# Product-key attention: keys kept channel-major and scaled by spread denominators, values alone transposed

**Profile.** How to read it: one execution, slowest core, us unless ns; L and a number is a source line. 1 busy time by engine, 2 the same in 40 slices (tenths; PEclk the granted TensorE clock), 3 DMA queues, 4 the chain that set the end, 5 groups by cost and what they waited for, 6 DMA issues and landing times. The chain is left out here.

```text
span 9817.6 us, 168484 instructions
## 1 busy us (share of the span) xinstructions
PE 9032.9 (92%) x62410; PEld 5326.6 (54%) x62410; DVE 5117.5 (52%) x13004; ACT 4389.2 (45%) x8749; POOL 1285.6 (13%) x1700
## 2 busy tenths in 40 slices
PE   6999999999999998758788759999999999999998
PEld 4555545555544365434564645666666666666665
DVE  2233222222233365545335977777777777777764
ACT  2222222222223275534443645555555555555554
POOL 1111111111100022401000220111111111111110
PEclk7788999999999999859997879999999999999998
DMA  6677797888856502301000014444444444444442
GB/s 167 166 193 197 193 258 208 231 230 211 229 141 164 143 2 50 64 14 37 16 2 5 3 33 111 112 110 109 108 109 109 109 109 108 108 108 108 109 118 63
DMA packets 783514, 1144.95 MB, mean 117 GB/s; under 512 B 132868, under 2 KB 558456, under 8 KB 758872
## 3 DMA queue, kind: packets, MB, share of 16 engines
q1 hardware_dynamic: 731640, 956.00, 39.2%
q0 software_dynamic: 51072, 178.29, 4.9%
HBM read 783.42 MB, written 199.49 MB: 100 GB/s over the span
## 5 line engine op out<-in xcount | busy, mean ns | idle before, releaser
L2771 PE MATMUL pk_kv<-pk_wt,pk_table 128*128 128x384 f32 x8192 | 2978.7, 485 | 0.0
L3164 DVE SCALAR_TENSOR_TENSOR pk_wt<-pk_sc,pk_ex 128x768 f32<-128x768 f32 x2048 | 1956.3, 956 | 1090.6 <-ACT pk_ex L2937 1076.1
L2937 ACT ACTIVATE pk_ex<-pk_sc,pk_shift 128x768 f32<-128x768 f32 x2048 | 1835.1, 900 | 1097.8 <-PE pk_sc L2759 1097.7
L2771 PEld LDWEIGHTS pk_kv<-pk_wt,pk_table 128*128 128x128 f32 x8192 | 1493.2, 189 | 686.1
L657 ACT ACTIVATE ft_vtmp<-ft_pa,ft_conv_b 128x512 f32<-128x512 f32 x512 | 352.3, 688 | 1928.7 <-PE ft_pa L545 1928.7
L538 PE MATMUL ft_pa<-ft_img,ft_conv_w 96*32 96x504 f32 (+1 forms) x9216 | 1118.3, 621 | 1.5 <-DMA ft_img<-ft_acts_scratch 1.5
L2759 PE MATMUL pk_sc<-pk_stack,pk_sel 96*128 96x384 bf16 x4096 | 1008.1, 327 | 1.4 <-DVE pk_wt L3164 1.3
L769 DVE SCALAR_TENSOR_TENSOR ft_anew<-ft_vtmp 128x512 f32<-128x512 f32 x512 | 354.6, 693 | 864.3 <-ACT ft_vtmp L657 817.7
L2759 PEld LDWEIGHTS pk_sc<-pk_stack,pk_sel 96*128 96x128 bf16 x4096 | 376.2, 99 | 576.5 <-issue 313.2
L538 PEld LDWEIGHTS ft_pa<-ft_img,ft_conv_w 96*32 96x32 f32 x9216 | 269.2, 113 | 618.3 <-issue 546.0
L545 PE MATMUL ft_pa<-ft_inv_w,ft_zt 128*128 128x256 f32 x2048 | 601.7, 419 | 0.0
(11 more groups left out here) (480 smaller groups left out, 12334.5 us busy)
## 6 DMA issues: line engine op xcount, KB each, us to landing
ft_img<-ft_acts_scratch SPq DMA_DIRECT2D x1152, 256.0 KB
pk_table<-in_pk_table_dram SPq DMA_DIRECT2D x128, 2048.0 KB, 9.6
pk_stack<-pk_piece SPq DMA_DIRECT2D x3072, 48.0 KB, 2.2
ft_acts_scratch<-ft_anew POOLq DMA_DIRECT2D x192, 512.0 KB, 7.3
ft_img<-in_x_dram SPq DMA_DIRECT2D x128, 432.0 KB
ft_lines_scratch<-ft_y POOLq DMA_DIRECT2D x200, 256.0 KB, 6.2
ft_y<-ft_lines_scratch SPq DMA_DIRECT2D x400, 128.0 KB, 6.4
f_share<-f_share_scratch SPq DMA_DIRECT2D x32, 768.0 KB, 7.8
```

The costliest lines, as they stand in the source:

```text
L2771: mm = pe.matmul(KV[u][:, 0:TG], table[:, u, 2 * c + k, :], wt[:, g % 3, k, :], start=(c == 0 and k == 0), stop=(c == STEPS - 1 and k == 1))
L2937: act.activation(ex[:, g % 2], SC[g % 2][:, :, 0:TG], ACT.Exp, bias=shift[:]).then_inc(ex_ready, 1)
L3164: dve.scalar_tensor_tensor(wt[:, g % 3], SC[g % 2][:, :, 0:TG], 0.0, ex[:, g % 2], ALU.is_ge, ALU.mult).then_inc(wt_ready, 1)
```

**Starting point.**

- time, median of 3: 9822.56 us (9800.98 to 9827.01)
- profiled execution, its own time: 9819.42 us
- its span in the profile: 9817.6 us
- PE busy: 9032.9 us (92%)
- DVE busy: 5117.5 us (52%)
- ACT busy: 4389.2 us (45%)
- POOL busy: 1285.6 us (13%)
- table products, L2771, x8192: 2978.7 us, mean 485 ns
- weighting, L3164, x2048: 1956.3 us, mean 956 ns

**Task.**

```python
kv_scores, indices = _pk(x, Wq_pk, pk_keys)     # top 16 of 4,096 per token and head, softmax of the scores
ind = indices + offsets[None, None, :, None]
k = jnp.einsum('bnhk,bnhkd->bnhd', kv_scores, keys_table[ind])
v = jnp.einsum('bnhk,bnhkd->bnhd', kv_scores, values_table[ind])
sim = jnp.einsum('bihd,bjhd->bhij', q, k)
sim = jnp.where(causal, sim, neg)
attn = jax.nn.softmax(sim, axis=-1)
out = jnp.einsum('bhij,bjhd->bhid', attn, v)
out = out.transpose(0, 2, 1, 3).reshape(b, n, HEADS * DIM)
return out @ Wo
```

**Modification.** The bank of a head holds 64 key and 64 value channels. VectorE now multiplies the key half where it lies, channel-major, by the reciprocal denominators of the 384 tokens, into `keys_t`, from which the attention scores read directly. For this the denominators are also stored head-major in DRAM (a transposed store with elements of 4 bytes), and one row per head is loaded to all 128 partitions (`spread_rden`). ScalarE copies only the value half, TensorE turns only that (64 partitions, 64 columns), and VectorE multiplies it as before. `att_key`, `keep_att_key` and the tiles `ktok` and `kt` are gone. In odd heads the table has its two halves swapped, so that keys come out on the partitions on which the queries of that head lie.

```diff
@@ sync
                 sp.dma_start(rden_scratch[m, 128 * b:128 * b + 128, :], rdb[:, B % 2]).then_inc(rd_out[B % 2], 16)
+                sp.dma_start(rden_rows[m, :, 128 * b:128 * b + 128].rearrange("h t -> t h"), rdb[:, B % 2],
+                             allow_slow_non_contiguous=True).then_inc(rd_out[B % 2], 16)
...
+            def spread_rden(a):
+                if a >= 2:
+                    sp.wait_ge(keys_ready, a - 1)
+                sp.dma_start(rden_all[:, a % 2], rden_rows[a // HEADS, a % HEADS:a % HEADS + 1, :].to_broadcast([128, TG])
+                             ).then_inc(rden_all_in[a % 2], 16)
...
             for b in range(BLOCKS):
                 keep_rden(0, b)
+            spread_rden(0)
             move(0)
...
+                        if a + 1 < HEADS * NG:
+                            spread_rden(a + 1)
@@ tensor
                     if a >= 2:
                         pe.wait_ge(kvs_ready, a - 1)
+                        pe.wait_ge(keys_ready, a - 1)
...
                 for s in range(G):
-                    mm = pe.transpose(X[0:T, 128 * s:128 * s + 128], kvs[:, a % 2, T * s:T * s + T], ident[:])
+                    mm = pe.transpose(X[0:T, E * s:E * s + E], kvs[value_rows(a), a % 2, T * s:T * s + T],
+                                      ident[value_rows(a), value_rows(a)])
                 mm.then_inc(kvt_done, 1)
...
-            def att_key(k):
-                take("x", kt_ready, k + 1)
-                pe.wait_ge(kvn_ready, HEADS * (k // G + 1))
-                for j in range(4):
-                    mm = pe.transpose(X[:, T * j:T * j + T], ktok[:, k // G % 2, k % G, 128 * j:128 * j + 128],
-                                      ident[0:T, 0:T])
-                mm.then_inc(kt_done, 1)
-
             def att_scores(k):
                 pe.wait_ge(q_ready, k + 1)
-                pe.wait_ge(kt_ready, k + 1)
+                pe.wait_ge(keys_ready, HEADS * (k // G + 1))
...
-                if c == 5 and n >= 1:
-                    att_key(k)
@@ scalar
-                act.activation(kvs[:, a % 2], KV[a % 2][:, 0:TG], ACT.Copy).then_inc(kvs_ready, 1)
+                act.activation(kvs[value_rows(a), a % 2], KV[a % 2][value_rows(a), 0:TG], ACT.Copy).then_inc(kvs_ready, 1)
...
-                if c == 7 and n >= 1:
-                    keep_att_key(k)
@@ vector
+            def normal_keys(a):
+                m, h, rows = a // HEADS, a % HEADS, key_rows(a)
+                dve.wait_ge(kv_step, STEPS * (a + 1))
+                dve.wait_ge(rden_all_in[a % 2], 16 * (a // 2 + 1))
+                if h == 0 and m >= 2:
+                    dve.wait_ge(o_done, G * (m - 1))
+                dve.tensor_tensor(keys_t[rows, m % 2, h // 2, :], KV[a % 2][rows, 0:TG], rden_all[rows, a % 2, :], ALU.mult
+                                  ).then_inc(keys_ready, 1)
...
-                kv = X[0:T, :].rearrange("t (s f) -> t s f", s=G)
-                dve.tensor_tensor(ktok[:, m % 2, :, 64 * h:64 * h + 64], kv[:, :, 0:E], r, ALU.mult)
-                dve.tensor_tensor(v[:, m % 2, :, 64 * h:64 * h + 64], kv[:, :, E:2 * E], r, ALU.mult).then_inc(kvn_ready, 1)
+                now = X[0:T, 0:G * E].rearrange("t (s e) -> t s e", s=G)
+                dve.tensor_tensor(v[:, m % 2, :, 64 * h:64 * h + 64], now, r, ALU.mult).then_inc(kvn_ready, 1)
...
+                if c == 2 and a >= 1:
+                    normal_keys(a - 1)
                 if c == 4 and a >= 1:
                     normal_kv(a - 1)
...
+                if c == 18:
+                    normal_keys(a)
                 if c == 20:
                     normal_kv(a)
```

More of the change, by code:

```diff
@@ L2570, in build_product_keys @@
         rden_scratch = nc.dram_tensor("pk_rden_scratch", [NG, TG, HEADS], F32).ap()
+        rden_rows = nc.dram_tensor("pk_rden_rows", [NG, HEADS, TG], F32).ap()
         ident = sb("ident", [128, 128])
@@ L2595, in build_product_keys @@
         kvs = sb("kvs", [128, 2, TG])
-        ktok, v = sb("ktok", [T, 2, G, 512]), sb("v", [T, 2, G, 512])
-        qt, kt = sb("qt", [128, 4, T]), sb("kt", [128, 4, T])
+        keys_t, v = sb("keys_t", [128, 2, 4, TG]), sb("v", [T, 2, G, 512])
+        rden_all = sb("rden_all", [128, 2, TG])
+        qt = sb("qt", [128, 4, T])
         p, pt, ot = sb("p", [T, 2, 4, T]), sb("pt", [T, 2, 4, T]), sb("ot", [128, 4, T])
@@ L2613, in build_product_keys @@
         kvs_ready, kvt_done, kvn_ready = sem("kvs_ready"), sem("kvt_done"), sem("kvn_ready")
-        q_done, q_ready, kt_done, kt_ready = sem("q_done"), sem("q_ready"), sem("kt_done"), sem("kt_ready")
+        q_done, q_ready, keys_ready = sem("q_done"), sem("q_ready"), sem("keys_ready")
+        rden_all_in = [sem(f"rden_all_in{u}") for u in range(2)]
         s_done, top_ready, exp_done = sem("s_done"), sem("top_ready"), sem("exp_done")
@@ L2622, in build_product_keys, with key_rows, value_rows @@
         in_front = lambda m, b: m == 0 or (m == 1 and b == 0)
+        def key_rows(a):
+            return slice(64 * (a % 2), 64 * (a % 2) + 64)
+        def value_rows(a):
+            return key_rows(a + 1)
         @block.sync
@@ L2647, in keep_rden @@
                 sp.dma_start(rden_scratch[m, 128 * b:128 * b + 128, :], rdb[:, B % 2]).then_inc(rd_out[B % 2], 16)
+                sp.dma_start(rden_rows[m, :, 128 * b:128 * b + 128].rearrange("h t -> t h"), rdb[:, B % 2],
+                             allow_slow_non_contiguous=True).then_inc(rd_out[B % 2], 16)
                 if b == BLOCKS - 1:
                     for k in range(2):
-                        sp.wait_ge(rd_out[k], 16 * ((B + 2 - k) // 2))
+                        sp.wait_ge(rd_out[k], 32 * ((B + 2 - k) // 2))
                     if m >= 2:
@@ L2837, in att_scores @@
                     q = slice(64 * (h % 2), 64 * (h % 2) + 64)
-                    mm = pe.matmul((X, Y)[h % 2][0:T, T * (h // 2):T * (h // 2) + T], qt[q, h // 2, :], kt[q, h // 2, :],
+                    mm = pe.matmul((X, Y)[h % 2][0:T, T * (h // 2):T * (h // 2) + T], qt[q, h // 2, :], keys_t[q, k // G % 2, h // 2, T * (k % G):T * (k % G) + T],
                                    start=False, stop=True, skip_group_check=True)
@@ L2852, in att_values @@
                 pe.wait_ge(pt_ready, 2 * k + 2)
+                pe.wait_ge(kvn_ready, HEADS * (k // G + 1))
                 for h in range(HEADS):
@@ L2975, in keep_att_query @@
                 act.activation(qt[:].rearrange("p j t -> p (j t)"), Y[:, 0:384], ACT.Copy).then_inc(q_ready, 1)
-            def keep_att_key(k):
-                act.wait_ge(kt_done, k + 1)
-                act.activation(kt[:].rearrange("p j t -> p (j t)"), X[:, 0:384], ACT.Copy).then_inc(kt_ready, 1)
             def att_exp(k, b):
@@ L3072, in moments @@
                 size_ = 1.0 / E
-                xc = ktok[:, 0].rearrange("t s f -> t (s f)")[:, 0:CHUNK * E].rearrange("t (s e) -> t s e", e=E)
-                sq = ktok[:, 0].rearrange("t s f -> t (s f)")[:, CHUNK * E:].rearrange("t (s e) -> t s e", e=E)
+                xc = v[:, 0].rearrange("t s f -> t (s f)")[:, 0:CHUNK * E].rearrange("t (s e) -> t s e", e=E)
+                sq = v[:, 0].rearrange("t s f -> t (s f)")[:, CHUNK * E:].rearrange("t (s e) -> t s e", e=E)
                 setup(dve.tensor_reduce(mean[:], H[:], AX.X, ALU.add))
@@ L3155, in ranks @@
                 if B >= 2:
-                    dve.wait_ge(rd_out[B % 2], 16 * (B // 2))
+                    dve.wait_ge(rd_out[B % 2], 32 * (B // 2))
                 dve.reciprocal(rdb[:, B % 2], rsum[:]).then_inc(rd_ready, 1)
@@ L3226, in _ @@
                                     pass
+            normal_keys(HEADS * NG - 1)
             normal_kv(HEADS * NG - 1)
@@ L3452, in constants @@
     both = both.reshape(8, 4, 16, 4, 2, 8, 128).transpose(0, 5, 2, 3, 1, 4, 6)
-    d["pk_table"] = np.ascontiguousarray(both).reshape(8, 128, 32, 128)
+    both = np.ascontiguousarray(both).reshape(8, 128, 32, 2, 64)
+    both[1::2] = both[1::2, :, :, ::-1, :].copy()
+    d["pk_table"] = both.reshape(8, 128, 32, 128)
     d["pk_wo"] = np.ascontiguousarray(a["L3_ffn_Wo"].reshape(4, 128, 64).transpose(1, 0, 2))
```

**Estimate beforehand.** TensorE was taken to bound the product-key stage, so removed work shortens time nearly one to one. Terms -21 - 20 - 3 + 3 + 3 = -38 us took 9822.6 to 9785 us, range 9765 to 9808.

**Effect.** The kernel now needs 2.3% more time.

The changed kernel takes 10044.34 us, median of 3 runs (10029.44 to 10056.99), against 9822.56 us before: a ratio of 1.0232, 95% interval 1.0204 to 1.0261. It is 222 us slower. The profiled execution took 10029.44 us, its span is 10027.6 us.

What follows compares the result with a forecast made beforehand.

Steps and rivals of the forecast that it cites:

- SyncE's queue, which is idle between heads: Product-key stage: denominator spread and transposed store use this queue; only the first spread, ahead of the first stack, costs 3 us once.
- the way to the other side: Strongest counter-case: 4-byte stores hold SyncE's queue or the extra multiplication lands late; 0.45 us per head, 58 us, about 9843 us.
- The turn of the keys back: Key transpose of each of 64 samples on TensorE, removed: 0.33 us each, 21 us saved.
- the serial chain of the last four samples: In the last four samples ScalarE's copy and the key turn stand in series; removing them saves some 3 us.
- The shorter turn of a head: TensorE's transposes for each of 128 heads, 64 columns instead of 128: 0.16 us saved a head, 20 us in all.
- VectorE's extra multiplication: Key multiplication over 384 columns instead of 256: 0.2 us more a head on VectorE, charged 3 us of new stalls.

**Why the prediction was wrong.**

The forecast was 9785 us, 38 us faster; the change measured 10044.34 us, 222 us slower.

**The main cause, which the forecast charged at next to nothing.** The change adds a store of reciprocal denominators in elements of 4 bytes, 1,024 of them, and directly behind it, in SyncE's sequence, the load of the next head's row of denominators, for which VectorE must wait before it multiplies the keys. The store landed in 9.6 us at the median, where the same bytes in rows of 32 land in 1.5. Two heads of each group of eight got their row too late: VectorE waited 168 us in 31 places over the stage, and TensorE, which had nothing to multiply meanwhile, lost 144.2 us in the slots with a turn (a slot is one step of score and table products with the side work that stands beside it; a turn is the transpose of a finished head). This and the slower clock that followed it (below) make up the loss. Two runs show that this is the cause. With only the order swapped, the row issued ahead of the store, the kernel took 9804.56 us, ratio 0.9971 (0.9955 to 0.9987) to the kernel before. With only the store's layout changed to 32-byte rows (so that the keys are scaled by other denominators), it took 9795.49 us, 0.9972 (0.9947 to 0.9997). The multiplication of the keys and the loads of rows were unchanged in both. The store put into the kernel before by itself, with nothing behind it, changed nothing: 0.9991 (0.9973 to 1.0009).

**The step that failed.** The forecast said that the load of the rows (the spread) and the store "go through SyncE's queue, which is idle between heads", and charged them 3 us once, at the start of the stage. The start did cost next to nothing: 96.6 us from the stage's first TensorE instruction to its first score product, instead of 96.5. The cost came inside the stage, where the forecast had none. Idle time of a queue is room for issuing. What counted was when a transfer lands, and against which deadline: in one kind of place the row was issued 7 us before the end of its head (7450.12 and 7457.09), stood behind a store that takes 9.6 us at the median, and let VectorE go only at 7464.07, after 4.72 us of waiting; in the other SyncE itself waited 9.06 us for the store and issued the row only when the head was over (7390.47). The forecast did name these stores as the way to the other side, with 0.45 us in each of 128 heads and 9843 us. That had the suspect right, and its size and shape wrong: 31 heads of 128, with 4.7 us each (144.2 / 31).

**A second term that the forecast did not have: the clock.** After an idle time of 5.56 us TensorE ran from 7398 to 7406 us at a granted clock of 0.50, 1.2 GHz, though it was busy throughout. Such a stretch goes with 29 of the 31 stalls, 246 us at 0.50 in all, and between 5900 and 9700 us the kernel before has none. The slots with the attention's query, which follow the late turn, summed to 230.5 us instead of 166.4, and the plain slots above their median to 39.8 instead of 11.7: 92 us in all that no wait shows, and nearly all of it lies in slots at the lower clock. The Trainium skill, in "TensorE: Matmul & The Clock Gate", Part 1, has the two levels of 1.2 and 2.4 GHz and a fall to the lower one through idle time; the trace agrees, with 5.56 us of idle time ahead of this stretch.

**The turn of the keys back, forecast at 21 us: right.** 60 slots of 1.95 us became plain slots of 1.62, 19.8 us. The 3 us for the serial chain of the last four samples came true as well: the end of the stage behind the last slot took 67.0 us instead of 70.0, and 66.2 with the order swapped. The whole stage with the order swapped is 18.4 us shorter than before (3906.2 and 3924.6 us): these two gains, less some 5 us that the other slots are longer.

**The shorter turn of a head, forecast at 20 us: nothing.** I took the new turn to cost between half of the old 0.44 us and four passes at the 0.08 us of a pass in a row of eight, and left out how the first begins. Such slots took 2.06 us before and 2.07 after. A turn put back to 128 partitions and 128 columns, all else equal, gave a stage 1.0 us shorter (9801.61 us, ratio 0.9968 against 0.9971). The first weight load of the half turn, 64 partitions instead of 128, starts only together with its own product, where the full one starts 0.32 us ahead. So the turn begins 0.09 us later behind the table products, and the 0.08 us that it is shorter go into that. What holds the half load back stays open.

**VectorE's extra multiplication, charged at 3 us: small, as forecast.** It takes 0.55 us for 384 columns instead of 0.41 for 256. With the store out of the way, TensorE's weight loads wait for the weighting for 58.4 us over the stage, as much as before (58.4), and plain slots are 12.9 us above their median instead of 11.7.

So without the stall the change was worth 18 us of the stage and not 38, because one of its gains does not exist. The measured ratio, 0.9971 (0.9955 to 0.9987), is too wide to show that difference; the stages show it.

**What to carry to other kernels.**

A new transfer with a reader is priced by its landing and by the reader's deadline, and a slow transfer issued ahead of it in the same sequence counts against that deadline. Here the store in single elements did no harm behind the urgent load, and neither did a store in rows of 32 bytes ahead of it. An engine that is the bottleneck pays for a stall twice, once in idle time and again at the lower clock: here 144 us and 92 us. A smaller transpose need not be a cheaper one: four of 64 columns and 64 partitions, set between full-array products, cost a slot what four of 128 and 128 did. Compare whole slots, not passes.

**What the runs showed of the hardware.**

- A 4 KB store from 128 partitions to DRAM landed in 1.5 us as 128 pieces of 32 bytes, and in 9.6 us as 1,024 pieces of 4 bytes (medians of 25 and 24). The count of packets under 512 B rose from 132,868 to 184,836, 51,968 more, of which 48 stores of 1,024 elements are 49,152. The Trainium skill, in "DMA: Bandwidth & Descriptors", Specifications, has 512 B as the least size for full rate; this store lies below that in both forms, and the form with fewer and larger pieces landed 8.1 us sooner.
- A transfer of 192 KB issued in 0.5 us behind such a store landed late even where SyncE did not wait for it: issued at 7450.12, it let VectorE go at 7464.07. The median of such loads from issue to landing was 3.5 us where the row was issued ahead of the store.
- Idle times of TensorE of 2.4 to 8.9 us, 29 of them, each went with a stretch at a granted clock of 0.50, 246 us in all.
- A weight load of 64 partitions by 96 columns started only together with its product (5962.26), one of 128 partitions by 96 columns 0.32 us ahead of its own (7313.60 and 7313.92), behind full-array table products in both cases. The Trainium skill, in "TensorE: Matmul & The Clock Gate", Part 3, The mechanism, says of weight loads that they overlap running products "only when row_grp differs" (the group of array rows that an instruction uses), and also that a load into the background weight buffer is pulled ahead. The full-array load here overlapped a product on the same rows, so the first rule alone does not hold for it; no run here shows which buffer a load went to.
